# First token tile of a decoder layer: scores, exponentials and weight remainders in another order

**Trace summary.** How to read it: one execution, slowest core, us unless ns; L and a number is a source line. 1 busy time by engine, 2 the same in 40 slices (tenths; PEclk the granted TensorE clock), 3 DMA queues, 4 the chain that set the end, 5 groups by cost and what they waited for, 6 DMA issues and landing times.

```text
span 763.0 us, 13142 instructions
## 1 busy us (share of the span) xinstructions
PE 738.5 (97%) x4649; PEld 632.4 (83%) x4649; DVE 514.5 (67%) x997; ACT 276.1 (36%) x604; POOL 370.0 (48%) x368
## 2 busy tenths in 40 slices
PE   6899999899999999999999999999999999999996
PEld 4688888888888888888888888888888888888874
DVE  4789999767665756665675567566656655577777
ACT  4656666523232322322232223223232322133425
POOL 7667666835444444434463444445344634352204
PEclk9999999999999999999999999999999999999999
DMA  7810040223433233222222232322232223240002
GB/s 195 216 35 18 17 127 4 60 70 98 111 83 70 63 83 90 56 55 82 55 55 55 82 73 62 86 81 55 55 82 55 56 56 83 50 115 3 1 1 110
DMA packets 107875, 53.54 MB, mean 70 GB/s; under 512 B 80449, under 2 KB 96961, under 8 KB 107841
## 3 DMA queue, kind: packets, MB, share of 16 engines
q1 hardware_dynamic: 107008, 51.51, 26.6%
q10 hardware_dynamic: 576, 1.05, 0.4%
q0 software_dynamic: 256, 0.52, 0.3%
HBM read 32.62 MB, written 2.10 MB: 46 GB/s over the span
## 4 chain that ended last, share of the span: by engine, by line
PE 89%; POOL 4%; DVE 3%; issue 2%; ACT 1%; DMA 0%; POOLq 0%; SPq 0%; DVEq 0%; ACTq 0%
PE bank L781 23%; PE bank L717 22%; PE bank L519 15%; PE s_bank L793 7%; PE bank L543 3%; PE bank L765 2%; PE bank L572 2%; PE bank L939 2%; PE s_bank L765 1%; DVE arena_r L1670 1%; POOL arena_f L1442 1%; PE s_bank L623 1%; POOL arena_f L1437 1%; PE bank L774 1%; PE bank L748 1%
## 5 line engine op out<-in xcount | busy, mean ns | idle before, releaser
L781 PE MATMUL bank<-arena_r 128*128 128x512 f32 x768 | 192.0, 399 | 0.0
L717 PE MATMUL bank<-arena_r 128*128 128x512 f32 x720 | 185.3, 400 | 0.5 <-DVE arena_r L1670 0.5
L1048 ACT ACTIVATE arena_r<-bank 128x256 fp32r<-128x256 f32 (+2 forms) x201 | 87.7, 460 | 217.1 <-PE bank L748 105.8
L781 PEld LDWEIGHTS bank<-arena_r 128*128 128x128 f32 x768 | 139.6, 188 | 27.5
L717 PEld LDWEIGHTS bank<-arena_r 128*128 128x128 f32 x720 | 130.7, 188 | 29.6 <-DVE arena_r L1670 0.8
L519 PE MATMUL bank<-arena_r 128*128 128x256 f32 (+1 forms) x1056 | 147.2, 294 | 1.2 <-DVE arena_r L1670 0.8
L519 PEld LDWEIGHTS bank<-arena_r 128*128 128x128 f32 x1056 | 137.4, 191 | 8.0 <-DVE arena_r L1670 1.1
L1670 DVE TENSOR_TENSOR arena_r<-bank,arena_r 128x256 fp32r<-128x256 f32 (+2 forms) x201 | 99.4, 514 | 47.0 <-ACT arena_r L1048 46.3
L1511 POOL TENSOR_TENSOR arena_f<-arena_f 128x512 f32<-128x512 f32 x30 | 39.2, 1305 | 110.2 <-DVE arena_f L1862 110.2
L1911 DVE COPY_PREDICATED arena_f<-mask_i,small 128x512 f32<-128x512 int32 x32 | 41.7, 1303 | 52.0 <-ACT arena_f L1048 52.0
L1879 DVE TENSOR_TENSOR arena_f<-bank,arena_f 128x512 f32<-128x512 f32 x64 | 43.9, 686 | 42.7 <-PE bank L781 42.5
(11 more groups left out here) (163 smaller groups left out, 1048.1 us busy)
## 6 DMA issues: line engine op xcount, KB each, us to landing
arena_f<-arena_f SPq DMA_DIRECT2D x120, 128.0 KB, 2.5
arena_f<-in_L_xattn_Wo SPq DMA_DIRECT2D x8, 1024.0 KB, 5.6
arena_f<-in_L_xattn_Wq SPq DMA_DIRECT2D x14, 512.0 KB, 4.0
arena_f<-in_x SPq DMA_DIRECT2D x8, 256.0 KB
arena_f<-in_x SPq DMA_DIRECT2D x1, 2048.0 KB, 9.5
arena_f<-in_L_xattn_Wk SPq DMA_DIRECT2D x8, 256.0 KB, 3.0
arena_f<-in_L_xattn_Wv SPq DMA_DIRECT2D x8, 256.0 KB, 3.3
arena_f<-in_ctx SPq DMA_DIRECT2D x8, 256.0 KB, 3.1
```

Source lines behind the costliest of these rows:

```text
L717: mm = pe.matmul(BQ2[f][:], w2q_s[a][:, e, j, f, :], xT[b][:, e, tok], start=(e == 0 and n == 0), stop=(e == EC - 1 and n == 2))
L781: mm = pe.matmul(BO2[i][:], at2[a][:, h, i * P:(i + 1) * P], w2o_s[b][:, h, :], start=(h == 0 and n == 0), stop=(h == HG - 1 and n == 2))
L1048: act.activation(dst, src, ACT.Copy).then_inc(done, 1)
```

**Timings so far.**

| | before |
|---|---|
| device time, median of 3 (range) | 766.34 us (765.5 to 769.43) |
| the profiled execution | 764.84 us, span 763.0 us |
| TensorE matmul busy | 738.5 us (97%) |
| VectorE, ScalarE, GpSimd busy | 514.5, 276.1, 370.0 us |
| chain that ended last | TensorE 89%, GpSimd 4%, VectorE 3% |
| granted TensorE clock, mean | 0.996 |

**Reference program.**

```python
# x, ctx: (16, 64, 512), fp32; 32 query heads and 8 key/value heads in both attentions
def layer(x, ctx, ...):
    # self-attention, head width 16: the stage that the change touches
    q, k, v = rope(x @ Wq), rope(x @ Wk), x @ Wv
    scores = einsum('bqhd,bkhd->bhqk', q, k) / 4           # causal, 64 x 64 per head
    probs = softmax(where(causal, scores, -inf))
    x = layernorm(x + einsum('bhqk,bkhd->bqhd', probs, v) @ Wo)
    # cross-attention, head width 128, rope by position, integer mask
    x = layernorm(x + cross_attention(x, ctx, pos, mask, Wq2, Wk2, Wv2, Wo2))
    # dense 512 x 512, rows and tokens kept by softmax over 64 centroids
    return layernorm(x + clustered_dense(x, weight, bias, centroids, assignments))
```

**Change tried.** Only the first tile and what leads to it are touched; all later tiles keep their order. The first key transpose gets a bank of its own (3 in place of 0), so that it no longer waits for the remainder of the first queries. The causal bars are made before the remainder of tile 1's input. TensorE does score units 2 and 3 ahead of the projection of tile 1, and the key/value projection ahead of the table transposes and the query transposes. ScalarE makes the high parts of the four output-weight chunks after the copies of units 0 and 1, no longer before them, and does all four exponentials ahead of the table copies and the query copy. VectorE spreads the four remainders of the output weights over the tile, and takes all four maxima ahead of the first sum. GpSimd does all four subtractions first.

```diff
+        def key_bank(t):
+            return banks[3 if is_first(t) else 0]
...
             def k_turns(t):
                 pe.wait_ge(s_ks, t + 1)
-                pe.wait_ge(s_ql, t + 1)
+                if not is_first(t):
+                    pe.wait_ge(s_ql, t + 1)
                 for i in range(4):
-                    mm = pe.transpose(TX[:, i * P:(i + 1) * P], spread[:, i * P:(i + 1) * P], ident[:])
+                    mm = pe.transpose(key_bank(t)[:, i * P:(i + 1) * P], spread[:, i * P:(i + 1) * P], ident[:])
...
+                if not old:                      # TensorE, first tile
+                    s_stage(i, (2, 3), True)
+                    b_stage(i + 1, False)
+                    pe.wait_ge(s_rk, i + 1)
+                    pe.wait_ge(s_vr, i + 1)
+                    kv_stage(i + 1, False)
+                    table_turn()
+                    q_turns(i + 1)
+                    pt_stage(i, 0)
+                    pe.wait_ge(s_rq, i + 2)
+                    a_stage(i + 2)
+                    pt_stage(i, 1)
+                    k_turns(i + 1)
+                    pt_stage(i, 2)
+                    pt_stage(i, 3)
+                    return
...
                 value_raw(0)                     # ScalarE, first_steps
-                for h in range(HG):
-                    w1out_high(h)
...
+                if not old:                      # ScalarE, first tile
+                    for h in range(HG):
+                        w1out_high(h)
+                    expo(i, 0)
+                    scores_copy1(i, 2, True)
+                    expo(i, 1)
+                    scores_copy1(i, 3, True)
+                    expo(i, 2)
+                    expo(i, 3)
+                    table_copy(0)
+                    table_copy(1)
+                    q_high(i + 1)
+                    p_high(i, 0, True)
+                    p_high(i, 1, True)
+                    value_high(i)
+                    key_high(i + 1)
+                    x_high(i + 2)
+                    p_high(i, 2, True)
+                    p_high(i, 3, True)
+                    value_raw(i + 1)
+                    return
...
+                if not old:                      # GpSimd, first tile
+                    sub(i, 2, True)
+                    sub(i, 3, True)
+                    norm(i, 0)
+                    query_sum(i + 1)
+                    norm(i, 1)
+                    key_sum(i + 1)
+                    norm(i, 2)
+                    norm(i, 3)
+                    value_low(i)
+                    return
...
+                causal_bars()                    # VectorE, first_steps
                 x_low(1)
-                causal_bars()
                 q_low(0)
                 k_low(0)
-                for h in range(HG):
-                    dve.wait_ge(s_w1oh, h + 1)
-                    low(w1out[1][:, h, :], w1out_raw[:, h, :], w1out[0][:, h, :], s_w1ol)
...
                 largest(i, 1)                    # VectorE, first tile
+                if not old:
+                    w1out_low(0)
+                    w1out_low(1)
+                    largest(i, 2)
+                    largest(i, 3)
+                    total(i, 0)
+                    rope_q(i + 1, False)
+                    total(i, 1)
+                    total(i, 2)
+                    rope_k(i + 1, False)
+                    total(i, 3)
+                    q_low(i + 1)
+                    w1out_low(2)
+                    p_low(i, 0)
+                    w1out_low(3)
+                    p_low(i, 1)
+                    k_low(i + 1)
+                    x_low(i + 2)
+                    p_low(i, 2)
+                    p_low(i, 3)
+                    return
```

More of the change, by code:

```diff
@@ L671, in tile_steps @@
                     x1_stage(w, i)
[L672 to L677, removed]
+                s_stage(i, (2, 3), False)
+                pv_stage(v, 0, not oldest)
+                pv_stage(v, 1, not oldest)
                 q_turns(i + 1)
@@ L690, in tile_steps @@
                 k_turns(i + 1)
-                if old:
-                    wo_stage(v, i, not oldest)
+                wo_stage(v, i, not oldest)
                 pt_stage(i, 2)
@@ L1098, in key_high @@
                 copy(kT1[0].rearrange("p b i k -> p i b k"),
-                     banks[0][:].rearrange("p (i b k) -> p i b k", i=4, b=2), s_kh)
+                     key_bank(t).rearrange("p (i b k) -> p i b k", i=4, b=2), s_kh)
             def scores_copy1(v, u, first):
@@ L1154, in tile_steps @@
                 expo(i, 0)
-                scores_copy1(i, 2, not old)
+                scores_copy1(i, 2, False)
                 if oldest:
@@ L1158, in tile_steps @@
                 expo(i, 1)
[L1159 to L1164, removed]
+                scores_copy1(i, 3, False)
+                at_high(v, not oldest)
                 expo(i, 2)
                 q_high(i + 1)
-                p_high(i, 0, not old)
-                p_high(i, 1, not old)
+                p_high(i, 0, False)
+                p_high(i, 1, False)
                 value_high(i)
@@ L1176, in tile_steps @@
                     wq_high(0, 1)
-                p_high(i, 2, not old)
-                p_high(i, 3, not old)
+                p_high(i, 2, False)
+                p_high(i, 3, False)
                 value_raw(i + 1)
@@ L1487, in tile_steps @@
                     return
+                if not old:
[9 more added lines that the diff above has]
+                    return
                 query_sum(i + 1)
                 norm(i, 0)
-                sub(i, 2, not old)
+                sub(i, 2, False)
                 norm(i, 1)
                 key_sum(i + 1)
-                sub(i, 3, not old)
+                sub(i, 3, False)
                 norm(i, 2)
@@ L1717, in k_low @@
                 low(kT1[1].rearrange("p b i k -> p i b k"),
-                    banks[0][:].rearrange("p (i b k) -> p i b k", i=4, b=2),
+                    key_bank(t).rearrange("p (i b k) -> p i b k", i=4, b=2),
                     kT1[0].rearrange("p b i k -> p i b k"), s_kl)
@@ L1774, in first_steps, with w1out_low @@
                 rope_k(0, True)
+                causal_bars()
                 x_low(1)
-                causal_bars()
                 q_low(0)
                 k_low(0)
-                for h in range(HG):
-                    dve.wait_ge(s_w1oh, h + 1)
-                    low(w1out[1][:, h, :], w1out_raw[:, h, :], w1out[0][:, h, :], s_w1ol)
+            def w1out_low(h):
+                dve.wait_ge(s_w1oh, h + 1)
+                low(w1out[1][:, h, :], w1out_raw[:, h, :], w1out[0][:, h, :], s_w1ol)
             def tile_steps(i):
```

**Predicted.** TensorE, almost gapless from the second tile, passes on any shift of tile 1's scores; VectorE's queue sets their start. A 1.4 us head start, hardly enlarged, leaves 1.3 us gained: 764.9 us expected, between 763.2 and 767.0.

**After the run.** New time over old: 0.9978, so close to no change.

| | before | after |
|---|---|---|
| device time, median of 20 (range) | 766.48 us (764.72 to 769.82) | 764.71 us (763.59 to 767.52) |
| ratio to before, 95% interval | | 0.9978 (0.9968 to 0.9988) |
| the profiled execution, its span | 764.84 us, 763.0 us | 765.14 us, 763.3 us |
| mean granted clock of that execution | 0.996 | 0.992 |

The change gives 1.8 us by the medians, 0.22%.

The account below looks back on a forecast made before the run.

Parts of the forecast that it names:

- The removed wait gives 1.4 us at the start: Start of first tile: key transpose's 1.5 us wait goes, first real scores near 17.0 us, not 18.44, 1.4 us earlier.
- VectorE's queue decides when tile 1 starts: End of first tile: VectorE runs without pause from about 24.5 us, key remainder at 33.7, tile 1's scores at 33.6 to 33.8.
- the forecast's terms for that queue: VectorE before tile 1: four sums with reciprocals at 0.68 + 0.2, six subtractions at 0.65 to 0.69, 1.9 us rotations, about 9.2.
- The head start is kept: At tile 1's scores: 1.3 us gained against 34.96 us, the 1.4 us head start kept but hardly enlarged.
- the new order inside the tile: First tile: TensorE stands about 1.3 us between score pairs; the 1.9 us wait turns into VectorE time.
- the spread remainders of the output weights: VectorE in the first tile: remainders formerly outside the critical part now stand in it, subtractions at 0.65 to 0.69 us each.
- The clock matters little: First tile's projection: full clock instead of half ends it up to 1.4 us earlier, but VectorE's queue still decides.
- the prediction's own way to a slower end: Next projection: thin transposes drop the clock, 12 matmuls take 4.4 not 3.0 us; a second stretch and slipped queue give 768.
- The time: Whole kernel: 764.9 us, between 763.2 and 767.0; chance of within 0.5% 0.95, faster 0.03, slower 0.02.

**Why the prediction was right in its time, and where its steps missed.**

**The cause of the gain.** The change is 1.8 us faster (766.48 to 764.71 us, ratio 0.9978, 0.9968 to 0.9988) because the first key transpose no longer waits for the query remainder. With that start alone in the old kernel (the key transpose in its own bank, the causal bars made earlier), and nothing of the new tile order, the kernel took 764.27 us (ratio 0.9969, 0.9952 to 0.9985); with the new tile order alone it took 766.88 us (ratio 0.9999, 0.9986 to 1.0012). In the trace of the start alone, counted from the first query transposes, the first scores begin 1.53 us earlier than in the old kernel and tile 2's projection ends 1.55 us earlier. From that end on the program takes 723.8 to 724.1 us in all eight kernels that were traced. Part of the medians' difference goes with the clock: over executions with a mean granted clock of 0.995 or 0.996 alone, the change gives 1.4 us (765.14 to 763.75).

**The removed wait gives 1.4 us at the start.** Right: 1.53 us, of a wait of 1.5 us. The key bank alone is enough for it: with the causal bars left where they were the first scores begin at the same place, 2.76 us after the first query transposes, where the old kernel has 4.29. That kernel took 765.03 us (ratio 0.9983, 0.9964 to 1.0002).

**VectorE's queue decides when tile 1 starts.** Right, though the forecast's terms for that queue (four sums with reciprocals, six subtractions, the rotations) add up to 9.3 to 9.6 us and not to the 9.2 us stated; from the end of the fourth maximum (24.29 us) to the end of tile 1's key remainder (33.81 us) it took 9.5 us. After the change TensorE waits 0.8 us twice for VectorE ahead of the last two probability transposes. With the third and fourth output-weight remainder moved behind the tile's last probability remainder, those waits fell away and the kernel took 762.24 us (ratio 0.9935, 0.9916 to 0.9954).

**The head start is kept.** This step failed: 1.3 us was forecast at tile 1's scores and 0.84 us was there (20.81 less 19.97 us from the first query transposes). The forecast let the new order inside the tile lose 0.1 us. Measured, with half clock on tile 1's projection, it costs 0.70 us beside the old start and 0.72 beside the new one. The term that was mis-sized is the spread remainders of the output weights, priced at 0.65 to 0.69 us each, as they run where GpSimd computes nothing: the four took 1.16, 1.53, 0.97 and 0.93 us in their new places, each beside a GpSimd subtraction or product, and two GpSimd products took 2.49 us where they take 2.04 without such a subtraction beside them. The last two lie in VectorE's queue ahead of tile 1, some 0.6 us more than was summed. At full clock the new order costs even more: the last probability transpose of the first tile begins 18.53 us after the first query transposes in the changed kernel with TensorE's gaps filled by matmuls that nobody reads, and 17.18 us after them in the old kernel with only the new key bank. With those two remainders moved behind the probabilities it begins at 17.01 us.

**The clock matters little.** This step failed. TensorE fell from 2.4 to 1.2 GHz after having been idle much of the time: in the changed kernel it ran at half clock from about 16.6 to 23.4 us, and again from 33.7 to 37.1 us after it had been busy for 0.69 us of the window from 31 to 33 us. In the first stretch tile 1's projection ran late enough for VectorE to wait 0.36 us for it. With full clock there, in the changed kernel with filled gaps, the last probability transpose begins 0.74 us earlier (19.27 less 18.53), so VectorE's queue did not decide alone. The second fall is the prediction's own way to a slower end, a clock that drops again as the next projection starts. It took place in the profiled execution: tile 2's projection took 3.47 us in place of 2.94 and ended 0.56 us later than before instead of earlier. It doesn't take place alike in all executions. In the 20 of the changed kernel those with a mean granted clock of 0.995 or more took 763.59 to 764.8 us, and those with 0.992 took 765.14 to 767.52. The Trainium skill, in "TensorE: Matmul & The Clock Gate", section "What's actually happening", says that how many matmuls run slow at a kernel's start differs from run to run of the same kernel. The executions here agree in kind: the 20 of the changed kernel have mean clocks of 0.992 to 0.996. So the two profiled executions can't be set against each other as they stand. With matmuls that nobody reads put in TensorE's gaps, the trace of the changed kernel showed a clock of 1.00 from 14 us to the end of tile 2's projection and the median was 763.65 us; the old kernel with its first gaps filled took 764.86 us (ratio 0.997, 0.9955 to 0.9985), 1.6 us less than the 766.43 us without them in the same comparison. So the removed wait gives its 1.5 us at either clock: 1.56 us with half clock on tile 1's projection and 1.52 us without it. The change as a whole does not keep its gain. At full clock its last probability transpose begins only 0.17 us earlier than that of the old kernel (18.53 and 18.70 us, both with gaps filled). The medians of these two are 1.2 us apart; in their traces nearly all of the distance comes from a half-clock stretch from about 33 us, which only the old kernel showed. By the medians the filled gaps save 1.1 us in the changed kernel and 1.6 us in the old one, so the clock matters about as much as the whole change.

**The time.** 764.9 us was forecast for 764.71 measured. That it came so close is partly luck, through two misses of opposite sign: the new order lost 0.6 us more inside the tile than was summed, and the kernel before loses more to the clock in its timed runs than its one profiled execution, at 0.996, showed: its median of 20 is 1.6 us above that execution's 764.84 us, and 47 further timed executions have a median clock of 0.993. That second miss is an inference from the clocks listed, since only single executions were traced.

**What to carry to other kernels.**

Where the last part of a program is bound by one engine, look for the wait in front of it that a spare buffer removes; that one wait was the whole gain here, and in the traces the much larger reordering around it cost 0.7 us of it at half clock and 1.35 us at full clock. Before work of VectorE is spread into gaps, look at what GpSimd does beside it, since the price of a subtraction from a quiet place does not hold there. Here the two subtractions that stood ahead of the next tile's work gained most when they were put behind it: with the third and fourth output-weight remainder moved, the kernel took 762.24 us. When a change is worth a microsecond or two, read the granted clock in both traces first, and compare positions at equal clock before the spans are compared. A gain measured at one clock need not hold at the other.

**What the runs showed of the hardware.**

VectorE's subtraction of two SBUF operands (128x512) took 0.68 us while GpSimd did not compute, and up to 2.34 us beside it. In the changed kernel with the third and fourth output-weight remainder moved behind the first tile's probabilities, the profile's durations of these subtractions by source line (nanoseconds: shortest, median, longest) are:

```profile
L1713 DVE TENSOR_TENSOR arena_r<-arena_f,arena_r x4: 679/684/2336, 20.7 to 35.1; 128x512 fp32r<-128x512 f32 x4
```

The long one began at 20.7 us, behind the start of two GpSimd subtractions in that kernel's timeline, and it ended about 0.6 us after they did:

```profile
20.39 2.05 POOL L1469 TENSOR_TENSOR arena_f<-arena_f,small 128x512 f32<-128x512 f32 x2
20.67 2.94 DVE L1713 TENSOR_TENSOR arena_r<-arena_f,arena_r 128x512 fp32r<-128x512 f32 x2
```

The same subtraction with one operand in PSUM took 0.68 us beside GpSimd too. So the long one looks as if it waited for both of them and then ran at about its own speed; the profile shows its length, not what it waited for. The Trainium skill states this in "SBUF — State Buffer", section "SBUF: two separate sides": VectorE with two SBUF inputs and a GpSimd operation that reads SBUF shut each other out for whole instructions. The traces agree, and both engines lose time: in the changed kernel the two GpSimd subtractions beside VectorE's took 2.50 us, where they take 2.05 us in the trace above.
